# Neighbour tables: shared edge load, degree order by counting in 128 classes, and ranking in 32 chains

### Which function is being tuned?

```python
edge_index = jnp.stack([src, dst])
x = x + _L0_gnn_ref(_layernorm(x), ..., src, dst)      # softmax over the edges grouped by src
x = x + _L0_ffn_ref(_layernorm(x)[None], ...)[0]       # 8 experts, top 2
# the graph attention layers, twice: softmax over the edges grouped by dst
e = jax.nn.leaky_relu(alpha_s[src] + alpha_d[dst], 0.2)
ex = jnp.exp(e - m[dst])
alpha = ex / jax.ops.segment_sum(ex, dst, num_segments=n)[dst]
out = jax.ops.segment_sum(h[src] * alpha[:, :, None], dst, num_segments=n)
```

### What does the change do?

One stage loads both edge arrays once and prepares the digits of both graphs; each graph's value list is the other one's key list. ScalarE takes over the casts and part of the evacuation. The degree is counted in 32 chains (8 chains times 4 steps) and not in 8. The node order no longer comes from comparing all keys: the degree becomes one of 128 classes, class one-hots are summed by 50 matmuls, and the rank is the sum of the class's start, the earlier lanes of the class and the earlier tiles of the same lane. The starts of the 32 chains are added up on GpSimd in 31 dependent steps. The chunk-to-tile list is computed on GpSimd during the window stage. In the ranking, each of the four steps of a row has its own running count, so a step no longer waits for the advance of the step before it; the constant parts sit in a fixed operand; "same node" is one product of a key one-hot (64 lanes for node mod 64, 64 lanes for node div 64) in place of two, with the order mask added for all 8 tiles and all 8 cleaned up by ScalarE; the picked triple becomes a pair. The window stage's loop, the histogram's and the layers stay.

```diff
...
+def load_edges(nc, c, src_in, dst_in, ends):
...
+                for i in range(2):
+                    sp.wait_ge(cast_b[i], 1)
+                    sp.dma_start(ends[i].key_parts.rearrange("h (p e) -> p h e", e=ROWE), part_b[i][:, :, :]).then_inc(stored, 16)
+                sp.wait_ge(stored, 32)
+            @block.vector
+            def _(dve):
+                for i in range(2):
+                    dve.memset(raw[i][ready:EROWS, :], KEY_PAD).then_inc(padded, 1)
+                for i in range(2):
+                    dve.wait_ge(edges_in[i], 48)
+                    dve.tensor_single_scalar(cut[i][:, 0, :], raw[i][:, :], P - 1, ALU.bitwise_and).then_inc(cut_done[i], 1)
+                    dve.tensor_single_scalar(cut[i][:, 3, :], raw[i][:, :], 7, ALU.logical_shift_right).then_inc(cut_done[i], 1)
+                    dve.tensor_single_scalar(cut[i][:, 1, :], raw[i][:, :], P // 2 - 1, ALU.bitwise_and).then_inc(cut_done[i], 1)
+                    dve.tensor_single_scalar(cut[i][:, 2, :], raw[i][:, :], 6, ALU.logical_shift_right).then_inc(cut_done[i], 1)
+                    dve.tensor_scalar(above[i][:, :], raw[i][:, :], float(DUMMY), float(P), ALU.is_ge, ALU.mult).then_inc(valued[i], 1)
...
+                    act.wait_ge(cut_done[i], 2)
+                    act.activation(part_f[i][:, 0, :], cut[i][:, 0, :], ACT.Copy).then_inc(cast_f[i], 1)
+                    act.activation(part_f[i][:, 1, :], cut[i][:, 3, :], ACT.Copy).then_inc(cast_f[i], 1)
+                    act.wait_ge(cut_done[i], 4)
+                    act.activation(part_b[i][:, :, :], cut[i][:, 0:3, :], ACT.Copy).then_inc(cast_b[i], 1)
+                for i in range(2):
+                    for k, out in enumerate((ends[i].lo_c, ends[i].hi_c)):
+                        act.wait_ge(turned[i], k + 1)
+                        for x in range(EX):
+                            act.activation(out[:, :, x, :], turn[i][k][:, x, 0:EROWS].rearrange("p (q u) -> p u q", u=EU),
+                                           ACT.Copy).then_inc(evacuated_act, 1)
...
-                    step(dve.tensor_scalar(skey[:, :], deg[:, :], 4000.0, 4096.0, ALU.min, ALU.mult))
-                    step(dve.tensor_tensor(skey[:, :], skey[:, :], node_f[:, :], ALU.add))
...
-                    for t in range(n_dve):
-                        if t >= 2:
-                            dve.wait_ge(ranked, t - 1)
-                        dve.tensor_scalar(junk[0][:, :], keys_bc[:, :], skey[:, t:t + 1], 0.0, ALU.is_gt, ALU.add,
-                                          accum_out=above_v[:, t:t + 1]).then_inc(ranked, 1)
...
+                    step(dve.tensor_reduce(deg[:, :], counts[:, :, :].rearrange("p c t -> p t c"), AX.X, ALU.add))
+                    step(dve.tensor_scalar(cls[:, :], deg[:, :], -1.0, -float(P - 1), ALU.mult, ALU.max))
+                    step(dve.tensor_scalar(cls[:, :], cls[:, :], float(P - 1), None, ALU.add))
+                    dve.tensor_tensor(oh_cls[:, :, :], cls[:, :].unsqueeze(2).to_broadcast([P, NT, P]),
+                                      c.iota_f[:, 0:P].unsqueeze(1).to_broadcast([P, NT, P]), ALU.is_equal).then_inc(classed, 1)
+                    step(dve.tensor_tensor(equal[:, :, :], cls[:, :].unsqueeze(2).to_broadcast([P, NT, NT]),
+                                           cls[:, :].unsqueeze(1).to_broadcast([P, NT, NT]), ALU.is_equal))
+                    step(dve.tensor_tensor(equal[:, :, :], equal[:, :, :], c.earlier_tile[:, :, :], ALU.mult))
+                    step(dve.tensor_reduce(within[:, :], equal[:, :, :], AX.X, ALU.add))
+                    step(dve.memset(upto[:, 0:1], 0.0))
+                    dve.wait_ge(class_sums, 1)
+                    step(dve.tensor_tensor_scan(upto[:, 1:P + 1], c.ones[:, :], cls_ps[:, 1, :], 0.0, ALU.mult, ALU.add))
+                    step(dve.tensor_tensor(upto[:, 0:P], upto[:, 0:P], cls_ps[:, 0, :], ALU.add))
+                    step(dve.tensor_tensor(sel[:, :, :], oh_cls[:, :, :], upto[:, 0:P].unsqueeze(1).to_broadcast([P, NT, P]), ALU.mult))
+                    step(dve.tensor_reduce(rank[:, :], sel[:, :, :], AX.X, ALU.add))
+                    step(dve.tensor_tensor(rank[:, :], rank[:, :], within[:, :], ALU.add))
+                    step(dve.tensor_copy(rank_i[:, 0, :], rank[:, :]))
...
+                    step(dve.tensor_tensor(by_tile[:, :, :], oh_tile[:, :, :], deg[:, :].unsqueeze(2).to_broadcast([P, NT, NT]), ALU.mult))
+                    dve.tensor_reduce(sdeg[:, :], by_tile[:, :, :].rearrange("p s t -> p t s"), AX.X, ALU.max).then_inc(maxed, 1)
+                    dve.tensor_tensor(oh_lane[:, :, :], rank_f[:, 0, :].unsqueeze(2).to_broadcast([P, NT, P]),
+                                      c.iota_f[:, 0:P].unsqueeze(1).to_broadcast([P, NT, P]), ALU.is_equal).then_inc(valued, 1)
+                    dve.tensor_tensor(oh_val[:, 0, :, :], oh_tile[:, :, :], c.tile_row[:, :].unsqueeze(2).to_broadcast([P, NT, NT]), ALU.mult).then_inc(valued, 1)
+                    dve.tensor_scalar(oh_val[:, 1, :, :], oh_tile[:, :, :], c.lane_f[:, 0:1], None, ALU.mult).then_inc(valued, 1)
...
-                    step(dve.tensor_tensor(tile_past[:, :, :], chunk_f[:, :].unsqueeze(2).to_broadcast([P, CPL, NT]),
-                                           cum[:, 1:NT + 1].unsqueeze(1).to_broadcast([P, CPL, NT]), ALU.is_ge))
-                    step(dve.tensor_reduce(tile_f[:, :], tile_past[:, :, :], AX.X, ALU.add))
...
+                    dve.wait_ge(started, XC)
+                    dve.tensor_tensor(start[:, :, :], start[:, :, :],
+                                      base_of[:, :].unsqueeze(1).to_broadcast([P, XC, NT]), ALU.add).then_inc(based, 1)
+                    dve.wait_ge(sums, 1)
+                    step(dve.tensor_copy(g.order[:, :], order_ps[:, :]))
+                    dve.wait_ge(halved, 1)
+                    step(dve.tensor_tensor(start[:, :, :], start[:, :, :], fixed[:, :, 0, :], ALU.subtract))
+                @block.gpsimd
+                def _(pool):
+                    pool.memset(start[:, 0, :], 0.0).then_inc(started, 1)
+                    pool.wait_ge(counted, 1)
+                    for k in range(1, XC):
+                        pool.wait_ge(started, k)
+                        pool.tensor_tensor(start[:, k, :], start[:, k - 1, :], counts[:, k - 1, :], ALU.add).then_inc(started, 1)
+                    pool.wait_ge(maxed, 1)
+                    pool.partition_all_reduce(mdeg[:, :], sdeg[:, :], P, RMAX).then_inc(maxed, 1)
...
-                        act.activation(junk[1][:, :], keys_bc[:, :], ACT.Sign, bias=nskey[:, t:t + 1],
-                                       accum_out=sign_v[:, t:t + 1]).then_inc(signs, 1)
...
+                    act.wait_ge(based, 1)
+                    act.activation(fixed[:, :, 0, :], start[:, :, :], ACT.Copy).then_inc(halved, 1)
...
+                    pe.wait_ge(classed, 1)
+                    for k, w in enumerate((c.before_b, c.ones_b)):
+                        for t in range(NT):
+                            last = pe.matmul(cls_ps[:, k, :], w[:, :], oh_cls[:, t, :], start=(t == 0), stop=(t == NT - 1))
+                    last.then_inc(class_sums, 1)
+                    pe.wait_ge(valued, 3)
                     for t in range(NT):
-                        last = pe.matmul(sorted_ps[:, :], oh_lane[:, t, :], oh_val[:, t, :, :].rearrange("p a b -> p (a b)"),
-                                         start=(t == 0), stop=(t == NT - 1))
+                        for k in range(2):
+                            last = pe.matmul(order_ps[:, :], oh_lane[:, t, :], oh_val[:, k, t, :],
+                                             start=(t == 0 and k == 0), stop=(t == NT - 1 and k == 1))
                     last.then_inc(sums, 1)
...
-                            act.wait_ge(advanced, s)
-                            act.activation(snap[:, k, :, 0:NT], run[:, 0:CHAINS * NT].rearrange("p (q t) -> p q t", t=NT),
-                                           ACT.Copy).then_inc(snap_hi, 1)
+                            act.activation(snap[:, x, :, :], of_x(run, x).rearrange("p (q t) -> p q t", t=NT), ACT.Copy).then_inc(snapped, 1)
                             act.wait_ge(same_ready, s)
-                            act.activation(earlier[:, k, HALF:, :], same[:, k, HALF:, :], ACT.Relu, bias=c.minus1[:, 0:1]).then_inc(late_ready, 1)
+                            act.activation(earlier[:, k, :, :], same[:, k, :, :], ACT.Relu, bias=c.minus1[:, 0:1]).then_inc(earlier_ready, 1)
...
                         dve.wait_ge(found_ready, n)
-                        for half in range(2):
-                            oh = oh_hi[:, bass.ds(u, 1), x * CHAINS + 4 * half:x * CHAINS + 4 * half + 4, :]
-                            oh = oh.rearrange("p a t l -> p (a t) l").unsqueeze(2).to_broadcast([P, 4, 3, NT])
-                            dve.tensor_tensor(pick[:, k, 4 * half:4 * half + 4, :, :],
```

(107 more changed lines are left out.)

406 lines of the change are left out of this document (182 added, 224 removed).

### Where does the old version spend its time?

The page is one execution under the profiler, slowest core; times in us unless marked ns, Lnnn a source line. Parts: engine busy times, 40 slices in busy tenths (PEclk is TensorE's granted clock), DMA queues, the critical chain, the costliest instruction groups (busy, mean ns, idle before and its releaser), DMA issues. The chain is left out here.

```text
span 4811.1 us, 66612 instructions
## 1 busy us (share of the span) xinstructions
PE 2803.7 (58%) x14559; PEld 1992.6 (41%) x14560; DVE 2522.4 (52%) x7051; ACT 1523.0 (32%) x4485; POOL 1802.4 (37%) x1809
## 2 busy tenths in 40 slices
PE   5388655885545555564699822454545354445279
PEld 3373134721323333334699821333333233333267
DVE  6789786896467777714311143344444344444421
ACT  0427622284166767611244400000002000101134
POOL 0000000000277777520122246676774677666300
PEclk9989856897766766655799966666677677666579
DMA  0240003401466666510222123333332333333200
GB/s 19 71 157 18 8 14 106 140 0 60 140 168 180 180 181 183 146 55 27 60 89 71 51 72 93 92 92 85 92 91 59 84 93 91 89 93 87 67 18 21
DMA packets 269153, 413.89 MB, mean 86 GB/s; under 512 B 98337, under 2 KB 192053, under 8 KB 268721
## 3 DMA queue, kind: packets, MB, share of 16 engines
q0 software_dynamic: 98256, 295.59, 23.3%
q1 hardware_dynamic: 169124, 116.08, 8.0%
q10 hardware_dynamic: 1728, 1.72, 0.1%
HBM read 373.41 MB, written 39.84 MB: 86 GB/s over the span
## 5 line engine op out<-in xcount | busy, mean ns | idle before, releaser
L1077 PE MATMUL gt_part<-gt_wv,all_ident 128*128 128x260 f32 x1920 | 710.7, 537 | 816.1 <-DVE gt_wv L980 491.7
L897 POOL DMA_INDIRECT gt_rows<-h_rows,gt_idx x960 | 1003.4, 1045 | 457.3 <-issue 300.7
L1077 PEld LDWEIGHTS gt_part<-gt_wv,all_ident 128*128 128x128 f32 x1920 | 493.1, 268 | 1033.7 <-DVE gt_wv L980 556.9
L1077 PE MATMUL att_part<-att_wv,all_ident 128*128 128x264 f32 x960 | 377.4, 561 | 395.4 <-ACT att_wv L1059 153.4
L897 POOL DMA_INDIRECT att_rows<-kv_rows,att_idx x480 | 521.6, 1087 | 193.6 <-issue 192.1
L1054 ACT ACTIVATE gt_wv<-gt_score 128x20 f32<-128x20 f32 x240 | 57.1, 238 | 1362.5 <-issue 848.6
L1077 PEld LDWEIGHTS att_part<-att_wv,all_ident 128*128 128x128 f32 x960 | 253.7, 277 | 519.1 <-issue 369.1
L1059 ACT ACTIVATE att_wv<-att_rows,att_wv 128x32 f32<-128x32 f32 x1920 | 429.6, 308 | 106.7 <-issue 79.0
L980 DVE TENSOR_TENSOR gt_wv<-gt_rows,gt_wv 128x1024 f32<-128x1024 f32 x240 | 292.7, 1219 | 0.7 <-ACT gt_wv L1054 0.4
L994 DVE TENSOR_TENSOR gt_acc<-gt_acc,gt_part 128x260 f32 x240 | 101.9, 425 | 284.9 <-remote 233.3
L885 POOL DMA_INDIRECT at_own<-q_rows,all_order_s x25 | 24.5, 980 | 527.5 <-POOLq L713 520.2
(11 more groups left out here) (453 smaller groups left out, 5739.5 us busy)
## 6 DMA issues: line engine op xcount, KB each, us to landing
ixbs_parts_bc<-key_parts_s SPq DMA_DIRECT2D x28, 1024.0 KB, 6.2
ixbd_parts_bc<-key_parts_d SPq DMA_DIRECT2D x28, 1024.0 KB
ex_w<-in_W SPq DMA_DIRECT2D x16, 1024.0 KB
gt_rows<-h_rows,gt_idx POOLq DMA_INDIRECT x960
att_rows<-kv_rows,att_idx POOLq DMA_INDIRECT x480
y_rows<-ex_y POOLq DMA_DIRECT2D x55, 128.0 KB, 2.0
kv_rows<-qv_kv_all SPq DMA_DIRECT2D x5, 1300.0 KB
gt_idx<-neighbours_d SPq DMA_DIRECT2D x240, 2.0 KB
```

The lines of the kernel that those rows point to most:

```text
L897: pool.indirect_dma_start(out=rows[:, k, r, :], out_offset=None, in_=table, in_offset=bass.IndirectOffsetOnAxis(ap=idx[:, k, r:r + 1], axi ...
L1077: last = pe.matmul(part[:, k, 0:h * av], c.ident[:, :], wv[:, k, r, :, :].rearrange("p h f -> p (h f)"), start=(r == 0), stop=(r == ROUNDS ...
```

### What were the times without the change?

| | us |
|---|---|
| median of three runs (4815.18 to 4819.64) | 4817.78 |
| the profiled execution, its own time | 4812.69 |
| its span | 4811.1 |
| busy: PE, DVE, ACT, POOL | 2803.7, 2522.4, 1523.0, 1802.4 |
| mean granted TensorE clock | 0.742 |

### What did the forecast say?

The two tables stand wholly before the layers, so savings there come off the end; VectorE with its hand-overs paced the ranking, TensorE would after. 4818 - 21 (load) - 92 (order) - 80 (ranking) = 4625 us, 8 in 10 between 4575 and 4680.

### Did it help?

Run time went down by 4.9%.

The changed kernel takes 4579.35 us (median of nine, 4551.11 to 4594.16) against 4814.65 us: ratio 0.9512, 95% interval 0.9494 to 0.9531. The profiled executions have spans of 4811.1 and 4577.2 us, 233.9 us apart. In these traces the two tables end at 1144.1 us in the kernel before (not near 1127, as said ahead of the prediction) and at 921.3 us in the changed kernel.

The account below looks back on a forecast made before the run.

Parts of the forecast that it names:

- the load: Load stage: one stage for both graphs takes about 36 us in place of 57, minus 21 us.
- the order: Order stage: 83 us falls to 37 per graph, minus 46 each and 92 us together.
- the ranking: Ranking stage: 168 and 155 us for 208 and 195 in the two graphs, minus 80 us together.
- The sum of VectorE's steps: Order stage: VectorE's new chain of steps takes 30 to 35 us in all, 37 with the waits.
- The risk named for GpSimd's 31 dependent additions: Order stage: over a microsecond each, holding the stage; with two other risks ends near 4850 us; slower had chance 0.03.
- TensorE becomes the limit: Ranking: VectorE falls to some 95 us and ScalarE is near 85, so TensorE's 159 us sets the pace.
- its 159 us stays: Ranking: TensorE's time stays 159 us, with 48 matmuls a step for 44 but four fewer wide ones.
- start and end: Ranking: the stage's start and end, added to TensorE's 159 us to give 168 us for the first graph.
- VectorE, and the hand-overs with it, set the pace: Ranking before the change: VectorE busy 170.6 of 208 us, TensorE 159.2, so VectorE and its hand-overs were the limit.
- the window loop stays: Window stage: its loop is unchanged; no gain or loss was entered in the sum.

### Why was the prediction right in its total and wrong in its parts?

The prediction was 4625 us in 4575 to 4680, from savings of 21 us in the load, 92 in the order and 80 in the ranking. The measured 4579.35 us lies near the range's low end. By stages the tables took 222.8 us less: 40.6 in the load, 0.1 in the histogram, 101.7 in the order, 106.0 in the ranking, and 25.6 lost in the window stage. That the total stayed in the range is partly luck: all three savings were larger than forecast, and without the loss in the window stage, which the prediction didn't see, the kernel would have ended near 4554 us (an estimate, 4579.35 less 25.6), below the range.

The main causes are two of nearly equal weight. The node order costs 35.0 us per graph in place of 82.3 and 89.4, above all because twelve comparisons over 3,200 keys at 3.55 us on VectorE, 43 us a graph, are gone. The ranking costs 143 us per graph in place of 194.4 and 197.2. There TensorE and VectorE no longer hold each other up in every step, which by the run that puts these waits back is worth about 21 us a graph; the other 30 to 34 us go with less work in each step, which is worked out and not run.

**The load, mis-sized: 21 predicted, 40.6 measured.** The prediction counted one load spared and left the remaining one, 31 us and some more casts, as long as before. Both loads of the kernel before took 65.0 us in all, the new one and the short start of the second graph 24.4. VectorE waited 18.3 and 19.3 us in the two old loads for the edges, and 2.4 us in the new one. The old transfer of 103 rows ran at about 25 GB/s; the new one of 96 rows reached 430. With the shared load kept but the rows moved as 103 again, the histogram started at 34.0 us in place of 20.2. So 13.8 us of the gain are the transfer's shape, once the load is shared, and 26.8 the sharing with the casts that ScalarE took over. The sign was in the profile before: an 18 us wait for two arrays of 206 KB.

The Trainium skill, "DMA: Bandwidth & Descriptors", section "Why a DMA increments its semaphore by 16 and not by 1", says that a copy is spread over the largest number of engines up to 16 that divides the outer dimension of both its sides, which for 103 rows is one. The traces agree: 25 GB/s with 103 rows, over ten times that with 96.

**The order, right: 92 predicted, 101.7 measured.** The sum of VectorE's steps, 30 to 35 us by the width of each, was measured at 30.0 us busy, and the stage at 35.0 against 37 forecast. The risk named for GpSimd's 31 dependent additions didn't come true: they took 17.1 us in all, hidden behind 30 us of VectorE work. The stage before had a part that the prediction did not see: in the second graph VectorE stood 7.0 us waiting for GpSimd's first operation, and that is most of 89.4 against 82.3. And not all of the gain is the new way of ordering. In the first graph's 82.3 us, the chunk-to-tile list took 6.2, which the change only moved to the window stage, and VectorE waited 11.05 us for TensorE's products of 32-bit one-hots, for which bf16 products of 1.5 us stand now.

**The ranking, right in kind and mis-sized: 80 predicted, 106.0 measured.** In each of 52 steps TensorE marks the edges of the same node, looks up the running counts and advances them, ScalarE copies the counts (the snapshot), and VectorE picks each edge's own count out of the look-up. That TensorE becomes the limit was right: eight more matmuls per step made the changed kernel's ranking 24.0 and 24.4 us longer, about their full price at a spacing of 0.055 us, and 13 to 14 us more VectorE work changed it by plus 2.4 and minus 1.2. The mis-sized term is TensorE's price, "its 159 us stays", with "start and end" added to make 168; the stage took 143.2, of which TensorE was busy 127.6.

Three things were in the 159 us. It was read over 192 to 400 us, of which the last 14 belong to the window stage; inside the ranking TensorE was busy 149.9 us in 194.4. Its granted clock was 0.85, so for part of the stage it ran at 1.2 GHz; with 416 matmuls added it was busy 161.8 us at 0.97, and less 22.9 us for the added ones that leaves about 139 us for the same work (an estimate). The rest, 139 to 127.6 us, is a lighter step that the prediction took as equal: four wide matmuls fewer (0.22 us) against a look-up that is 0.11 us longer make about 6 us by these spacings, and about 5 stay unexplained. Working without waits in the loop, TensorE is granted 0.92 and 0.95. The busy time of an engine that waits often is no estimate of what it will take when it stops waiting.

The Trainium skill, "TensorE: Matmul & The Clock Gate", Part 1, says that the clock is gated by how busy the array has recently been. This case agrees: the granted clock of the same stage of the kernel before went from 0.85 to 0.97 when 416 matmuls were added to it, and the stage grew by 1.0 us.

**"VectorE, and the hand-overs with it, set the pace" before: only the hand-overs did.** In the kernel before, 13.4 us of added VectorE work lengthened the ranking by 3.2 and 3.8 us, and 416 added TensorE matmuls, 22.9 us at full clock, by 1.0 and minus 0.8 us. Neither engine's load as such was the limit: VectorE's gaps took up most of its added work, and TensorE's gaps about half, while its clock made good the rest by running the other matmuls faster. What the gaps came from was tested in the changed kernel. With three waits of the kernel before put back (the snapshot for the last advance, VectorE's pick for the snapshot, and each look-up for the pick of the look-up before it) and all work left as changed, the ranking took 164.5 and 163.2 us, 21.3 and 20.8 more. The first of these waits alone, the one that the 32 chains remove, cost nothing (142.7 and 142.5 us). So about 40% of the ranking's 51 and 55 us comes from freeing the two engines of each other, through the doubled look-up buffer and the pick that no longer stands behind the snapshot; which of these two counts, no run separates. The other 30 and 34 us go with the smaller work inside the same hand-overs: one pick of 0.57 us for two that took 0.84 together, no subtraction (0.37), less 0.11 for a look-up of 24 matmuls (0.75 us) in place of 16 (0.64). That is 0.53 us a step, or 28 us in 52 steps. This last split is worked out, not run.

What stays open is which wait closed the loop before. Moving VectorE's pick ahead of the subtraction there should have opened it and gained 25 to 45 us; it gained nothing (ratio 1.0003), since VectorE then waited 20.9 us for the same-node sums instead of 13.3. Opening one path let the next one bind.

**The window stage, missed: 0 predicted, 25.6 lost.** The prediction said that the window loop stays. The loop did; its first tile came late. The tile list was moved to GpSimd and ScalarE "beside" it, but ScalarE takes its share first and waits 14.8 us for GpSimd, and all weighting of one-hots waits behind it: 194.1 us in place of 181. With the list on VectorE behind the loop the stage took 180.7 and 180.2 us, at the price of a tail 5.4 us longer. In the order stage of the kernel before the list had cost 6.2 us a graph, so moving it beside the loop lost about 7 us a graph on balance.

### What carries over to other kernels?

Put work "on an idle engine" only where that engine's own queue doesn't hold something the critical stage needs next: one wait of 14.8 us on ScalarE in each graph gave back about a tenth of this change's gain. Where two engines hand over to each other in every step, measure by adding work to one of them at a time; if neither addition is felt, look for a buffer to double or an order to loosen, and expect the next path to bind if only one is opened. Look at TensorE's granted clock in such a test too, because it can hide what the added work costs. For a transfer, choose the outer dimension before the size: two arrays came in about 3 us as 96 and 7 rows each, and took 16 as 103.

### What did the runs show of the hardware that I had not expected?

- Extra TensorE work can be nearly free: with 416 matmuls more, the granted clock of the ranking before was 0.97 in place of 0.85 (second graph 0.93 in place of 0.79), and the stage's length changed by plus 1.0 and minus 0.8 us.
- GpSimd's first operation of another kind comes late. Its iota started 7 us into the stage behind an all-reduce, in the window stage after the change (282.04, stage from 274.7) and in the second graph's order stage before it (VectorE waited 7.0 us). In the first graph's order stage before the change, with no all-reduce ahead of it, it came at once (109.35, stage from 109.4). The first of the 31 additions took 3.4 us and the others 0.24; the all-reduce behind them took 3.58 us where it had taken 0.46. The Trainium skill, "GPSIMD Engine Reference", section "2.1 Instruction dispatch", puts a load of code, about 6 us, in front of the first call of a freshly loaded kernel; the 7 us are near it, and whether it is the same thing no run here shows.
- While GpSimd worked through the tile list, single 128-element one-hots of VectorE took 1.85, 1.28 and 0.84 us in place of 0.24. They end at 292.46, 293.92 and 294.95 us, each within about 0.15 us of the end of one of GpSimd's additions, by their lengths of 2.85, 1.39 and 0.94 us from 289.56 on. The Trainium skill, "SBUF — State Buffer", section "Who interferes with whom", says that VectorE in its two-port modes and GpSimd share one pair of ports, and that whoever issues first holds it for the whole instruction. The trace agrees in this: the three one-hots waited out one addition each, and VectorE's group of 416 grew from 99.8 to 103.8 us.
